# A depthwise band product whose low-tap pass uses 64 of the 128 array rows, two strips side by side

## The edit

The stacked rows now stand in another order. In the first strip the high terms of f and g*f are rows 0 to 63 and the low terms rows 64 to 127; in the second strip the low terms come first and the high terms are rows 64 to 127. The high taps still meet all 128 rows. The low taps meet only the 64 rows of the high terms: the product of low terms and low taps is left out. The two banks are worked in one stretch: 14 matmuls with low taps, alternating between the strips and so between the halves of the array rows and between the two banks; 28 with the high taps; then, after a wait for the first 14, the other 14 with low taps. Both band signals come at the end of the stretch.

```diff
-        terms = sb("terms", [P, SLOTS, BLOCKS, TERMS, TILE], F16)
+        terms = sb("terms", [P, SLOTS, COLS, 2 * STRIPS, HALF], F16)
...
+        def high_term(j, which):
+            return terms[:, slot_of(j), :, 0:4:3, which * TILE:(which + 1) * TILE]
+        def low_term(j, which):
+            return terms[:, slot_of(j), :, 1:3, which * TILE:(which + 1) * TILE]
...
+            for term in range(TERMS):
+                rows = slice(term * TILE, (term + 1) * TILE)
+                ins = nc.vector.tensor_copy(tap_own[rows, :], tap_coef[rows, term % 2, :])
...
@@ -862,38 +873,64 @@
                     for q in range(COLS):
                         ins = nc.tensor.transpose(
                             to[:, q * CM:(q + 1) * CM],
-                            terms[:, slot_of(j), STRIPS * q + s, :, :].rearrange("p a e -> p (a e)"), ident16[:, :])
+                            terms[:, slot_of(j), q, 2 * s:2 * s + 2, :].rearrange("p k e -> p (k e)"),
+                            ident16[:, :])
                     ins.then_inc(t_done, 1)
-            def half_bands(view, slot, s, lower, rows, first, last):
+            def share(view, q, s, slot, lower, rows):
                 a, b = rows
                 r = a + (BAND_ROWS if lower else 0)
+                lo, hi, c0, c1 = window(q)
+                return (view[:, :, a:b, lo:hi], ft[:, slot, s, q * CM:(q + 1) * CM],
+                        lambda band: band[:, :, r:r + b - a, c0:c1])
+            def high_taps(view, slot, s, lower, rows):
                 for q in range(COLS):
-                    lo, hi, c0, c1 = window(q)
-                    dst = view[:, :, a:b, lo:hi]
-                    stacked = ft[:, slot, s, q * CM:(q + 1) * CM]
-                    nc.tensor.matmul(dst, stacked, band_hi[:, :, r:r + b - a, c0:c1],
-                                     start=first and q == 0, stop=False, skip_group_check=True)
-                    ins = nc.tensor.matmul(dst, stacked, band_lo[:, :, r:r + b - a, c0:c1],
-                                           start=False, stop=last and q == COLS - 1, skip_group_check=True)
+                    dst, stacked, taps_of = share(view, q, s, slot, lower, rows)
+                    ins = nc.tensor.matmul(dst, stacked, taps_of(band_hi),
+                                           start=False, stop=False, skip_group_check=True)
                 return ins
+            def low_taps(shares, first=False, last=False):
+                ends = []
+                for q in range(COLS):
+                    for view, slot, s, lower, rows in shares:
+                        dst, stacked, taps_of = share(view, q, s, slot, lower, rows)
+                        own = HIGH_ROWS[s]
+                        ins = nc.tensor.matmul(dst, stacked[own, :], taps_of(band_lo)[own], start=first and q == 0,
+                                               stop=last and q == COLS - 1, skip_group_check=True)
+                        if q == COLS - 1:
+                            ends.append(ins)
+                return ends
             even_v, odd_v = band_view(even_bank), band_view(odd_bank)
-            def even_band(n, j):
+            def bands(n, j):
                 g = group_no(n, j)
+                full = (0, BAND_ROWS)
+                above = (0, HALO) if j == 0 else full
+                below = (HALO, BAND_ROWS) if j == 0 else full
+                late, now = slot_of((j - 1) % GROUPS), slot_of(j)
                 pe.wait_ge(ft0_ready, g + 1)
-                above = (0, HALO) if j == 0 else (0, BAND_ROWS)
-                below = (HALO, BAND_ROWS) if j == 0 else (0, BAND_ROWS)
-                half_bands(even_v, slot_of((j - 1) % GROUPS), 1, True, above, True, False)
-                half_bands(even_v, slot_of(j), 0, False, below, False, True).then_inc(even_done, 1)
-            def odd_band(n, j):
-                pe.wait_ge(ft1_ready, group_no(n, j) + 1)
-                half_bands(odd_v, slot_of(j), 0, True, (0, BAND_ROWS), True, False)
-                half_bands(odd_v, slot_of(j), 1, False, (0, BAND_ROWS), False, True).then_inc(odd_done, 1)
+                pe.wait_ge(ft1_ready, g + 1)
+                for ins in low_taps([(even_v, late, 1, True, above), (odd_v, now, 0, True, full)], first=True):
+                    ins.then_inc(low_done, 1)
+                high_taps(even_v, late, 1, True, above)
+                high_taps(even_v, now, 0, False, below)
+                high_taps(odd_v, now, 0, True, full)
+                high_taps(odd_v, now, 1, False, full)
+                pe.wait_ge(low_done, 2 * (g + 1))
+                even, odd = low_taps([(even_v, now, 0, False, below), (odd_v, now, 1, False, full)], last=True)
+                even.then_inc(even_done, 1)
+                odd.then_inc(odd_done, 1)
             def fuse(g, norm=None):
                 pe.wait_ge(ol_ready, half_no(g, ODD))
@@ -911,8 +948,7 @@
             def step(n, j, kind):
                 norm = j == NORM_AT and kind > 0
-                even_band(n, j)
-                odd_band(n, j)
+                bands(n, j)
                 if exists(kind, j, 2):
                     conv_in(*later(n, j, 2))
                 if exists(kind, j, 1):
@@ -936,7 +972,8 @@
                 image(n, 2)
             image(N - 2, 1)
             image(N - 1, 0)
-            half_bands(even_v, slot_of(GROUPS - 1), 1, True, (0, HALO), True, True).then_inc(even_done, 1)
+            low_taps([(even_v, slot_of(GROUPS - 1), 1, True, (0, HALO))], first=True)
+            high_taps(even_v, slot_of(GROUPS - 1), 1, True, (0, HALO)).then_inc(even_done, 1)
             pe.wait_ge(ol_ready, half_no(CHUNKS, EVEN))
             for h in range(2):
                 pe.wait_ge(y_added, Y_START + y_no(CHUNKS, h) - CT)
```

More of the change, by code:

```diff
@@ L37 @@
 TERMS = 4
-F_HI, F_LO, G_HI, G_LO = range(TERMS)
+HALF = P // 2
+F_OF, G_OF = range(2)
+HIGH_ROWS = (slice(0, HALF), slice(HALF, P))
 WIN_ROWS = TILE_ROWS + 2 * HALO
@@ L214, in build @@
         ft1_ready = sem("ft1_ready")
+        low_done = sem("low_done")
         odd_done = sem("odd_done")
@@ L347, in rest_of_f @@
             def rest_of_f(n, j):
-                view = terms[:, slot_of(j), :, :, :]
-                whole = f_all[:, :].rearrange("p (b e) -> p b e", e=TILE)
+                whole = f_all[:, :].rearrange("p (q s e) -> p q s e", s=STRIPS, e=TILE)
                 pool.wait_ge(fh_ready, group_no(n, j) + 1)
-                pool.tensor_tensor(view[:, :, F_LO, :], whole, view[:, :, F_HI, :], ALU.subtract)
+                pool.tensor_tensor(low_term(j, F_OF), whole, high_term(j, F_OF), ALU.subtract)
             def rest_of_gf(n, j):
-                view = terms[:, slot_of(j), :, :, :]
-                whole = gf_all[:, :].rearrange("p (b e) -> p b e", e=TILE)
+                whole = gf_all[:, :].rearrange("p (q s e) -> p q s e", s=STRIPS, e=TILE)
                 pool.wait_ge(gh_ready, group_no(n, j) + 1)
-                pool.tensor_tensor(view[:, :, G_LO, :], whole, view[:, :, G_HI, :],
+                pool.tensor_tensor(low_term(j, G_OF), whole, high_term(j, G_OF),
                                    ALU.subtract).then_inc(terms_ready, 1)
@@ L475, in make_f @@
                                      bias=bias_f[:, 0:1], scale=f_scale[:, 0:1]).then_inc(f_ready, 1)
-            def term(j, which):
-                return terms[:, slot_of(j), :, which, :]
             def round_f(n, j):
                 act.wait_ge(f_ready, group_no(n, j) + 1)
-                nc.scalar.activation(term(j, F_HI), f_all[:, :].rearrange("p (b e) -> p b e", e=TILE),
+                nc.scalar.activation(high_term(j, F_OF),
+                                     f_all[:, :].rearrange("p (q s e) -> p q s e", s=STRIPS, e=TILE),
                                      ACT.Copy).then_inc(fh_ready, 1)
@@ L490, in round_gf @@
                 act.wait_ge(gf_ready, group_no(n, j) + 1)
-                nc.scalar.activation(term(j, G_HI), gf_all[:, :].rearrange("p (b e) -> p b e", e=TILE),
+                nc.scalar.activation(high_term(j, G_OF),
+                                     gf_all[:, :].rearrange("p (q s e) -> p q s e", s=STRIPS, e=TILE),
                                      ACT.Copy).then_inc(gh_ready, 1)
@@ L633, in _ @@
             link(nc.vector.tensor_scalar(o_scale[:, :], o_scale[:, :], 1.0 / TOP, None, ALU.mult))
-            nc.vector.tensor_copy(tap_own[0:P // 2, :], tap_coef[0:P // 2, 0, :])
-            link(nc.vector.tensor_copy(tap_own[P // 2:P, :], tap_coef[P // 2:P, 1, :]))
+            for term in range(TERMS):
+                rows = slice(term * TILE, (term + 1) * TILE)
+                ins = nc.vector.tensor_copy(tap_own[rows, :], tap_coef[rows, term % 2, :])
+            link(ins)
             for k, width in enumerate((K1, K2)):
```

## The program it belongs to

```python
g = relu(x.mean((2, 3)) @ W_conv.T + b_conv)           # x after the group norm
f = relu(einsum('nchw,oc->nohw', x, W_conv) + b_conv)
kern1 = ((g[:, :, None] * wk + bk) * wck + bck).reshape(N, CM, 5, 5)
kern2 = ((g[:, :, None] * wk2 + bk2) * wck2 + bck2).reshape(N, CM, 3, 3)
o1 = dw_conv(f, kern1, dil=1, pad=2)
o2 = dw_conv(f, kern2, dil=2, pad=2)
y1 = einsum('nchw,oc->nohw', o1, W_fuse) + b_fuse
y2 = einsum('nchw,oc->nohw', o2, W_fuse) + b_fuse
return x_in + concatenate([y1, y2], axis=1)
```

## The kernel as it stood

| what | before |
|---|---|
| time, median of 3 | 1880.56 us (1880.06 to 1880.63) |
| the profiled execution's own time / its span | 1880.23 us / 1878.5 us |
| TensorE matmul busy / weight load busy | 1823.7 us (97%) / 1653.7 us (88%) |
| VectorE / ScalarE / GpSimd busy | 1567.1 us (83%) / 1411.7 us (75%) / 1468.1 us (78%) |
| granted clock of TensorE, mean | 0.999 |

### Profiler output for the unedited kernel

How to read it: one execution, slowest core, us unless ns; L and a number is a source line. 1 busy time by engine, 2 the same in 40 slices (tenths; PEclk the granted TensorE clock), 3 DMA queues, 4 the chain that set the end, 5 groups by cost and what they waited for, 6 DMA issues and landing times.

```text
span 1878.5 us, 61792 instructions
## 1 busy us (share of the span) xinstructions
PE 1823.7 (97%) x21212; PEld 1653.7 (88%) x21212; DVE 1567.1 (83%) x3283; ACT 1411.7 (75%) x2563; POOL 1468.1 (78%) x1448
## 2 busy tenths in 40 slices
PE   1899999999999999999999999999999999999997
PEld 1799999999999999999999999999999999999996
DVE  6888888888888888888888888888888888888865
ACT  1777777777777777777777777777777777777774
POOL 4778878788888788878788778788787788887883
PEclk9999999999999999999999999999999999999999
DMA  7366666666666666666666666666666666666733
GB/s 243 118 227 228 231 227 221 220 231 234 225 223 222 229 234 222 224 222 231 234 220 223 222 234 223 231 224 221 234 225 219 232 223 234 222 221 221 236 119 138
DMA packets 237433, 411.80 MB, mean 219 GB/s; under 512 B 7648, under 2 KB 237280, under 8 KB 237408
## 3 DMA queue, kind: packets, MB, share of 16 engines
q1 hardware_dynamic: 237408, 411.47, 64.9%
HBM read 205.92 MB, written 205.52 MB: 219 GB/s over the span
## 4 chain that ended last, share of the span: by engine, by line
PE 97%; DVE 2%; ACT 0%; SPq 0%; issue 0%; POOL 0%; DMA 0%; DVEq 0%; ACTq 0%; POOLq 0%
PE f_bank L812 11%; PE y_bank L812 10%; PE f_bank L814 10%; PE f_bank L813 10%; PE y_bank L814 10%; PE y_bank L813 9%; PE odd_bank L876 7%; PE odd_bank L878 7%; PE even_bank L876 7%; PE even_bank L878 6%; PE even_bank L863 5%; PE odd_bank L863 5%; DVE stats L591 1%; PE small_bank L830 1%; PE small_bank L836 0%
## 5 line engine op out<-in xcount | busy, mean ns | idle before, releaser
L344 POOL TENSOR_TENSOR x_lo<-x_ring,x_hi 128x448 fp32r<-128x448 f32 x896 | 945.8, 1066 | 350.6 <-ACT x_hi L461 344.2
L745 DVE SCALAR_TENSOR_TENSOR x_ring<-y_bank,bfuse,x_ring 128x448 f32 (+3 forms) x1024 | 574.1, 623 | 81.0 <-PE y_bank L814 76.6
L591 DVE BATCH_NORM_STATS2 stats<-x_ring 128x6 f32 (+1 forms) x896 | 508.1, 613 | 2.4 <-DMA x_ring<-in_x_dram 2.3
L461 ACT ACTIVATE x_hi<-x_ring 128x448 fp32r (+1 forms) x896 | 486.9, 569 | 0.0
L812 PE MATMUL f_bank<-x_hi,wn_hi 128*128 128x448 f32 (+1 forms) x896 | 347.6, 388 | 6.1 <-POOL wn_lo L368 4.8
L812 PE MATMUL y_bank<-o_hi,wfuse_hi 128*128 128x448 f32 x898 | 347.7, 387 | 2.5 <-DVE o_lo L733 1.4
L474 ACT ACTIVATE f_all<-f_bank,bias_f,f_scale 128x448 f32<-128x448 f32 x224 | 162.2, 724 | 248.0 <-PE f_bank L814 185.3
L814 PE MATMUL f_bank<-x_hi,wn_lo 128*128 128x448 f32 (+1 forms) x896 | 329.4, 368 | 0.0
L813 PE MATMUL f_bank<-x_lo,wn_hi 128*128 128x448 f32 (+1 forms) x896 | 329.2, 367 | 0.0
L814 PE MATMUL y_bank<-o_hi,wfuse_lo 128*128 128x448 f32 x898 | 327.2, 364 | 0.0
L813 PE MATMUL y_bank<-o_lo,wfuse_hi 128*128 128x448 f32 x898 | 323.5, 360 | 0.0
(11 more groups left out here) (111 smaller groups left out, 2928.4 us busy)
## 6 DMA issues: line engine op xcount, KB each, us to landing
x_ring<-in_x_dram SPq DMA_DIRECT2D x224, 896.0 KB, 6.1
out_dram<-x_ring SPq DMA_DIRECT2D x224, 896.0 KB, 4.5
wconv_raw<-in_L_conv_W_conv_dram SPq DMA_DIRECT2D x1, 256.0 KB
wfuse_raw<-in_L_conv_W_fuse_dram SPq DMA_DIRECT2D x1, 128.0 KB
bfuse<-in_L_conv_b_fuse_dram SPq DMA_DIRECT2D x2, 0.5 KB
taps_row<-in_L_conv_wck_dram SPq DMA_DIRECT2D x2, 0.0 KB
taps_row<-in_L_conv_bck_dram SPq DMA_DIRECT2D x2, 0.0 KB
bconv<-in_L_conv_b_conv_dram SPq DMA_DIRECT2D x1, 0.5 KB
```

Source lines behind the costliest of these rows:

```text
L344: pool.tensor_tensor(x_lo[:, s, t, 0:CHUNK], x_ring[:, t, bass.ds(at, CHUNK)], x_hi[:, s, t, 0:CHUNK].bitcast(F32), ALU.subtract).then_inc ...
L461: nc.scalar.activation(x_hi[:, slot_of(j), t, 0:CHUNK], x_ring[:, t, bass.ds(at, CHUNK)], ACT.Copy).then_inc(xh_ready, 1)
L591: ins = nc.vector.bn_stats(stats[:, t, bass.ds(BN * k, BN)], x_ring[:, t, bass.ds(at, CHUNK)])
L745: ins = nc.vector.scalar_tensor_tensor(xs, y_bank[t][:, lo:hi], bfuse[:, t % 2:t % 2 + 1], xs, ALU.add, ALU.add)
```

## Timing with the edit

Run time went up by 1.1%.

| what | after |
|---|---|
| time, median of 4 | 1900.30 us (1899.24 to 1901.58) |
| ratio to the kernel before (1880.43 us beside it) | 1.0106, 95% interval 1.0089 to 1.0124 |
| the profiled execution's own time / its span | 1899.71 us / 1898.0 us |

The kernel became about 20 us slower. The lines of the page after that answer to the table and to the earlier trace rows: the engines, then the chain that ended last, by engine.

A forecast was written before the change was run, and what follows sets the result against it. TensorE was taken to bound the kernel (97% of the chain). Pairs saving 95 to 125 us over 224 groups, less 54 us for mode changes, gave 1825 us against 1880.43 us before, range 1772 to 1930.

The forecast's parts named there:

- the partners of a pair stream together: Low-tap band matmuls on TensorE: a pair costs one slot, saving 0.57 us a group, or 0.46 us at 0.05 us a pair.
- The floor of 0.025 us for each partner: Half-height matmuls: a load with its matmul takes about 0.025 us; a pair then takes 0.05 us, saving 0.46 us a group.
- A change between whole and halved array: Four array mode changes a group in the bands, each costing 0.06 us: 0.24 us a group or 54 us given back.
- 0.2 us for the pairs there: Groups where j is 0: half the even bank's width was cheap already, so the pairs save about 0.2 us.
- the prediction's strongest way to a slower kernel: Array empties at each of four changes: 0.17 us each, 0.68 us a group, about 1925 us; slower overall had chance 0.34.
- the 125 us at the upper end: Upper end of the pairs' saving over all 224 groups, stated as 95 to 125 us.
- just covered: Odd transposes' wait for o_lo after the later even signal: stays covered, with no more than some 0.2 us left.

## Afterwards

### Why the prediction was wrong

**Main cause.** The change moved the signal that the even bank is done from the middle of the bands to their end. VectorE works its list in order, so everything behind the even bank came later against TensorE: its wait ahead of `o_lo` of the even bank, the low part that it makes first, rose from 1.03 to 1.64 us in the step shown above. Once per image, in step 3 of the seven steps (one for each group of 8 rows, counted from 0), TensorE itself needs a result from that list, the channel statistics of the next image, and that hand-over had no slack before. It became a wait of 1.02 us in each of 31 images, 32 us. With the new order and signals alone, on the whole array, the kernel took 1929.32 us instead of 1880.29: the loss does not come from the halved array. With the statistics averaged two products of the fuse (the product with W_fuse; 1.2 us) later and nothing else altered, the changed kernel took 1873.89 us instead of 1900.30: 26 us of the loss hang on this one wait, and it is then faster than the kernel before.

**What was right.** The prediction said that the partners of a pair stream together and save 0.46 to 0.57 us a group. The two passes of pairs take 0.30 us each (1015.62 to 1015.88, and one slot of 0.04) where the low half had 1.14 us: 0.54 us saved. The floor of 0.025 us for each partner, the low end of that range, did not show; a pair took the slot of one matmul. The Trainium skill, "TensorE: Matmul & The Clock Gate", Part 3, says that tiles in different row groups run at once and start about 4 ns apart; this trace agrees, with partners 0.00 to 0.01 us apart in the step shown.

**A term that was too small.** A change between whole and halved array was taken at 0.06 us, 0.24 a group. Read from the starts, the entry costs 0.09 us (0.30 us behind the last fuse product, 0.21 before), the first way out 0.09 us (0.13 where 0.04 follows on the whole array), the second entry 0.10 us (28 whole matmuls hold 1.24 us instead of 1.14), the second way out 0.10 us (0.13 where 0.03 follows): about 0.39 us a group. So an ordinary step gained 0.14 to 0.15 us (7.94 us instead of 8.09), not 0.2 to 0.3. In the group where j is 0 the even matmuls had half the columns, so there was less to save. The prediction took 0.2 us for the pairs there; the step became 0.08 us longer, which with the same 0.39 us of changes puts the saving at some 0.3 us. The Trainium skill, "TensorEngine Tiling (Array Packing)", Tiling Modes, states that changing the tiling mode drains TensorE, without a price. A full 0.17 us each, the prediction's strongest way to a slower kernel, was not seen, and that way did not make this one slower: with the pairs the kernel is 29 us faster than the same order without them. What the 0.1 us consists of was not tried.

The prediction's own sum has a slip beside this: 192 groups at 0.57 us and 32 at 0.2 us are 116 us, not the 125 us at the upper end.

**The step that failed.** The prediction followed the late even signal to one reader only, the transposes that overwrite the banks, found it "just covered", and stopped. That reader cost next to nothing: odd o_lo ends 0.40 us ahead of the odd transposes in the changed kernel, and 3.2 us of the matmuls' waits in the whole run are put down to o_lo there, 2.8 before. (The weight loads ahead of the transposes list 25.8 us of such waits against 3.0, but in the steps 0 and 5, where most of these stand, the transposes start on time.) The others behind the even bank in VectorE's list were not followed, and they are what the runs showed in its place:

- the channel statistics, read by TensorE in step 3: 1.02 us of waiting, in each of 31 images;
- the gain for the next image, a factor made on VectorE in step 5. ScalarE needs it to make f, and only then copies the second strip's transposes. The bands now also ask for that copy at their start instead of in the middle. The lines of VectorE, ScalarE and TensorE, before (step 5 starts at 1004.61) and then after (at 1015.62):

```profile
1010.13 0.20 DVE L702 TENSOR_SCALAR gain<-f_bank,bconv 128x1 f32<-128x1 f32 x1
1010.42 0.73 ACT L474 ACTIVATE f_all<-f_bank,bias_f,f_scale 128x448 f32<-128x448 f32 x1 [1.76 <-DVE gain L702]
```

```profile
1021.90 0.21 DVE L713 TENSOR_SCALAR gain<-f_bank,bconv 128x1 f32<-128x1 f32 x1
1022.20 0.73 ACT L484 ACTIVATE f_all<-f_bank,bias_f,f_scale 128x448 f32<-128x448 f32 x1 [2.35 <-DVE gain L713]
1022.82 0.91 ACT L467 ACTIVATE ft<-odd_bank 128x896 f16<-128x896 f16 x1
1023.87 0.19 PE L904 MATMUL even_bank<-band_lo,ft 64*128 64x80 f16 x1 [0.24 <-ACT ft L467]
```

The gain came 0.76 us later in the step (6.28 us into it instead of 5.52), the copy ended at 1023.73, and the next bands, due at 1023.57, started at 1023.87: step 5 lost 0.30 us by it.

The f that was late goes on to GpSimd, which makes the terms that step 6 transposes. In step 6 the even transposes came 0.14 us late:

```profile
1027.40 1.06 POOL L367 TENSOR_TENSOR terms<-gf_all,terms 128x448 f16<-128x448 f32 x1
1027.85 0.66 DVE L744 SCALAR_TENSOR_TENSOR o_lo<-odd_bank,o_scale,o_hi 128x448 fp32r<-128x448 f32 x1
1028.60 0.56 PE L874 MATMUL even_bank<-ident,terms 128*128 128x128 f16 x7
```

The profile names an o_lo for it, but the even bank's had ended at 1027.39, and odd o_lo, which ended at 1028.51, is not asked for by the even transposes: their code waits for the even bank's o_lo and for GpSimd's terms, and in step 2 they start 0.03 us before odd o_lo ends. So it was the terms, which ended at 1028.46.

**The account.** Per image, six steps at -0.145 us and the one where j is 0 at +0.08 would give -0.79 us, 25 us over 32 images, or about 1855 us. Against the gain of an ordinary step, step 3 lost 0.97 us, step 5 0.30 and step 6 0.14 us: +1.41. The sum is the measured +0.62 us. So of the 75 us between the forecast of 1825 us and the 1900.30 measured, about 30 lie in the price of the changes (25 us gained instead of 55) and about 44 in the readers that were not followed (31 times 1.41 us). That the measured time still falls inside the stated range is luck: the range reached that far for the emptying of the array, which did not come at that price. Of step 3 the averaging asked for later proves 0.83 us. That steps 5 and 6 hang on the late signal is supported by a run with both passes of pairs at the start and the even bank finished ahead of the odd one: both steps lost their surplus (7.99 and 7.98 us, 8.25 and 8.08 in the changed kernel) though the bands still asked for both strips at the start. That run took 1879.55 us, with 0.58 us of the wait for the statistics left. For step 5 the late signal and the earlier question for the second strip were not tried apart.

### What to carry to other kernels

When a change delays a signal, list everything behind it in the in-order engine's list, up to whatever the bottleneck reads, also the steps that come once per outer iteration; the slack of each is read in the trace before, at that step. A matmul that follows its neighbour by 0.40 us where the others take 0.20, as the averaging did here before the change, marks a hand-over that is already late. Halving the array paid here by what a pass held beyond its two changes of mode: 0.27 us saved against some 0.19 us of changes. By that working longer passes are worth more than many short ones; one long pass was tried only with a wait of 0.25 us inside it.

### What the runs showed of the hardware

Two fp16 matmuls with 96 columns on 64 rows each, each with its own weights, took one slot of 0.04 us when they used different halves of the rows and different banks. A change between whole and halved array cost 0.09 to 0.10 us each way. A wait of TensorE for its own matmuls cost 0.25 us (0.29 us between passes instead of 0.04).
